# The routed expert feed-forward at the end of a fused transformer layer: order of the expert products and of the last norm steps

### Which function is being tuned?

```python
out = out.transpose(0, 2, 1, 3).reshape(b, n, HEADS * DIM_HEAD)
return ln(out @ Wout, g_out)
...
def _L0_ffn_ref(x, ln_g, ln_b, rW, rb, W1, b1, W2, b2):
    E = 8; TOP_K = 2
    z = _layernorm(x, ln_g, ln_b)
    # router: softmax(z @ rW + rb), top 2, weights divided by their sum
    # y = sum over the two chosen experts of weight * (gelu(z @ W1[e] + b1[e]) @ W2[e] + b2[e])
```

### What was edited?

- In the loop, TensorE goes through `hidden(n + 2)` and `down(n)` side by side: two products of the first, then one of the second, and so on; `flip(n + 3)` stands after the second of four column groups.
- Before the loop, TensorE, ScalarE and VectorE now finish the router and the choice of chunk 2 (its places stand in the loop's step 0), and both norms' statistics of chunk 3. On VectorE the choice, the places and the tile table of chunk 1 come ahead of the second statistics of chunk 2.
- What is left of chunk 3 stands in steps of its own: shift in step 0, turned and split in steps 1 and 2, router in 3, centred in 4, exponential in 5, choice in 6, ranks in 7, places and table in 8.
- ScalarE loads the second half's numbers in the same step as TensorE; VectorE one step later than before, and it takes the result of a tile one step later. SyncE asks for the second half's table two steps sooner.
- ScalarE and GpSimd take the weight jobs of the last row tiles sooner; the last one is copied at row tile 13 and not 17.

```diff
@@ -2167,8 +2167,6 @@
 
         jobs = [(a["L0_ffn_rW"].rearrange("(c p) e -> p c e", p=P), wr[:, HI], wr[:, LO])] + gelu_weight_jobs(a, w1, w2, 2)
         NJ = len(jobs)
-        LAST = TT + 10
-        EARLY = TT + 4
         N = 2 * NTILE
         tiles = lambda c: slice(4 * c, 4 * c + 4)
         BOUNDED = "sums of ones over two experts a row, so that a tile's expert and place are within the tables"
@@ -2230,7 +2228,7 @@
 
                 start = firsts(0)
                 for n in range(N):
-                    if n == NTILE - 5:
+                    if n == NTILE - 7:
                         following = firsts(1)
                     if n == NTILE:
                         start = following
@@ -2323,7 +2321,7 @@
                     last.then_inc(ranked, 1)
 
                 def beside(t):
-                    for c in range(TC):
+                    for c in range(2):
                         if t - 4 * c == 9:
                             turn_z(c)
                         elif t - 4 * c == 10:
@@ -2340,8 +2338,10 @@
                         pe.wait_ge(small_loaded, 80)
                         nc.tensor.transpose(ps[:, 0, 0:E * FC], b1rows[:], k.ident32[0:E * FC, 0:E * FC]).then_inc(b1_turned, 1)
                     beside(t)
-                for t in range(TT, EARLY):
-                    beside(t)
+                rank(1)
+                turn_z(2)
+                route(2)
+                rank(2)
 
                 pe.wait_ge(tab_ready, 1)
                 expert = list(experts_of_tiles(PE_ENGINE, 0))
@@ -2361,57 +2361,67 @@
                                                        k.ident16[:])
                     last.then_inc(flipped, 1)
 
-                def hidden(n):
-                    if n == 0:
+                def hidden(n, f, i):
+                    if n == 0 and f == 0 and i == 0:
                         pe.wait_ge(w_lo, NJ)
                         pe.wait_ge(o_lo, 2 * TT)
-                    pe.wait_ge(flip_copied, n + 1)
-                    if n >= 4:
-                        pe.wait_ge(full_ready, FC * (n - 3))
+                    if f == 0 and i == 0:
+                        pe.wait_ge(flip_copied, n + 1)
+                        if n >= 4:
+                            pe.wait_ge(full_ready, FC * (n - 3))
+                    x, y = PRODUCTS[i]
+                    for kc in range(KC):
+                        of = w1[:, x, kc].rearrange("p e f -> p (e f)")
+                        last = nc.tensor.matmul(ph[:, n % 4, f * P:(f + 1) * P], of[:, bass.ds(expert[n] * F + f * P, P)],
+                                                zP[:, n % 2, y, kc, :], start=(i == 0 and kc == 0),
+                                                stop=(i == 2 and kc + 1 == KC))
+                    if f + 1 == FC and i == 2:
+                        last.then_inc(hid_ready, 1)
+
+                def down(n, f, i):
+                    if f == 0 and i == 0:
+                        pe.wait_ge(lo_ready, n + 1)
+                        if n + 2 < N:
+
+                            pe.wait_ge(flip_copied, n + 3)
+                        else:
+                            pe.wait_ge(y_taken, n - 1)
+                    x, y = PRODUCTS[i]
+                    of = w2[:, y].rearrange("p m h -> p (m h)")
+                    last = nc.tensor.matmul(py[:, n % 2, 0:H], parts[:, n % 2, x, f * P:(f + 1) * P],
+                                            of[:, bass.ds(expert[n] * (FC * H) + f * H, H)],
+                                            start=(f == 0 and i == 0), stop=(f + 1 == FC and i == 2))
+                    if f + 1 == FC and i == 2:
+                        last.then_inc(down_ready, 1)
+
+                def whole(n):
                     for f in range(FC):
-                        m = 0
-                        for x, y in PRODUCTS:
-                            for kc in range(KC):
-                                of = w1[:, x, kc].rearrange("p e f -> p (e f)")
-                                last = nc.tensor.matmul(ph[:, n % 4, f * P:(f + 1) * P],
-                                                        of[:, bass.ds(expert[n] * F + f * P, P)],
-                                                        zP[:, n % 2, y, kc, :], start=(m == 0), stop=(m == 5))
-                                m += 1
-                    last.then_inc(hid_ready, 1)
-
-                def down(n):
-                    pe.wait_ge(lo_ready, n + 1)
-                    if n + 2 < N:
-
-                        pe.wait_ge(flip_copied, n + 3)
-                    else:
-                        pe.wait_ge(y_taken, n - 1)
-                    m = 0
-                    for f in range(FC):
-                        for x, y in PRODUCTS:
-                            of = w2[:, y].rearrange("p m h -> p (m h)")
-                            last = nc.tensor.matmul(py[:, n % 2, 0:H], parts[:, n % 2, x, f * P:(f + 1) * P],
-                                                    of[:, bass.ds(expert[n] * (FC * H) + f * H, H)],
-                                                    start=(m == 0), stop=(m == 3 * FC - 1))
-                            m += 1
-                    last.then_inc(down_ready, 1)
+                        for i in range(3):
+                            hidden(n, f, i)
 
                 flip(0)
                 flip(1)
-                hidden(0)
-                hidden(1)
+                whole(0)
+                whole(1)
                 flip(2)
                 for n in range(N):
                     if n + 2 == NTILE:
                         pe.wait_ge(tab_ready, 2)
                         expert += list(experts_of_tiles(PE_ENGINE, 1))
-                    if n + 2 < N:
-                        hidden(n + 2)
-                    if n + 3 < N:
-                        flip(n + 3)
-                    down(n)
-                    if n % 2 == 0 and EARLY + n // 2 < LAST:
-                        beside(EARLY + n // 2)
+                    for f in range(FC):
+
+                        for i in range(3):
+                            if n + 2 < N:
+                                hidden(n + 2, f, i)
+                            down(n, f, i)
+                        if f == 1 and n + 3 < N:
+                            flip(n + 3)
+                    if n == 1:
+                        turn_z(3)
+                    elif n == 3:
+                        route(3)
+                    elif n == 7:
+                        rank(3)
 
             @block.scalar
             def _(act):
@@ -2456,27 +2466,35 @@
                     act.wait_ge(centred, c + 1)
                     nc.scalar.activation(L, L, ACT.Exp).then_inc(exps, 1)
 
-                after = {0: 2, 2: 3, 3: 4, 4: 6, 5: 7, 7: 9, 9: 11, 11: 12, 12: 13, 13: 15, 15: 16, 17: 17}
+                after = {0: 2, 2: 3, 3: 4, 4: 6, 5: 7, 7: 9, 8: 10, 9: 12, 10: 13, 11: 14, 12: 16, 13: 17}
                 n = 0
 
                 def beside(t):
-                    for c in range(TC):
-                        if t - 4 * c in (6, 8):
+                    for c in range(3):
+                        if t - 4 * c in (6, 8) and t < 16:
                             root(2 * c + (t - 4 * c) // 8)
                             normal(2 * c + (t - 4 * c) // 8)
-                        elif t - 4 * c == 10:
+                        elif c < 2 and t - 4 * c == 10:
                             z_part(c)
                             sent_part(c)
-                        elif t - 4 * c == 11:
+                        elif c < 2 and t - 4 * c == 11:
                             exp(c)
 
-                for t in range(EARLY):
-                    if t < TT:
-                        o_part(t)
+                for t in range(TT):
+                    o_part(t)
                     beside(t)
                     while n < after.get(t, 0):
                         weight(n)
                         n += 1
+                root(5)
+                normal(5)
+                root(6)
+                z_part(2)
+                normal(6)
+                sent_part(2)
+                exp(2)
+                root(7)
+                normal(7)
 
                 act.wait_ge(tab_ready, 1)
                 expert = list(experts_of_tiles(ACT_ENGINE, 0))
@@ -2499,17 +2517,21 @@
                 flip_copy(0)
                 flip_copy(1)
                 gelu(0)
+                gelu(1)
                 flip_copy(2)
                 for n in range(N):
-                    if n + 1 == NTILE:
+                    if n + 2 == NTILE:
                         act.wait_ge(tab_ready, 2)
                         expert += list(experts_of_tiles(ACT_ENGINE, 1))
-                    if n + 1 < N:
-                        gelu(n + 1)
                     if n + 3 < N:
                         flip_copy(n + 3)
-                    if n % 2 == 0 and EARLY + n // 2 < LAST:
-                        beside(EARLY + n // 2)
+                    if n + 2 < N:
+                        gelu(n + 2)
```

(84 more changed lines are left out.)

### What did one profiled run look like?

One profiled execution on the slowest core, in us unless ns is written; L12 is line 12 of the kernel. 1 busy time (PEld: TensorE's weight loads), 2 busy tenths in 40 slices (PEclk: granted clock), 3 DMA queues, 4 the chain that ended last, 5 costly groups with the idle time before them and its releaser, 6 DMA issues. The chain is left out here.

```text
span 2021.3 us, 82376 instructions
## 1 busy us (share of the span) xinstructions
PE 1656.9 (82%) x34384; PEld 1401.4 (69%) x34384; DVE 1455.5 (72%) x3005; ACT 1195.6 (59%) x2253; POOL 1121.4 (55%) x1000
## 2 busy tenths in 40 slices
PE   4999648999999999999996228769999988658795
PEld 3555338999999999999995125547777776547684
DVE  5777647777778787788774459869999985765456
ACT  3222315777777777777772346668888875543342
POOL 1222306888788888888881104457777764533321
PEclk7999777999999999999997669889999999768898
DMA  4000253000000000000001202422111103322333
GB/s 120 0 0 0 54 118 51 12 13 12 12 12 12 12 13 17 15 5 4 4 5 51 63 6 64 95 75 63 42 55 49 42 22 113 110 75 65 101 111 126
DMA packets 113159, 91.89 MB, mean 45 GB/s; under 512 B 66624, under 2 KB 99048, under 8 KB 112728
## 3 DMA queue, kind: packets, MB, share of 16 engines
q1 hardware_dynamic: 108180, 75.45, 14.0%
q0 software_dynamic: 3744, 10.28, 1.5%
q10 hardware_dynamic: 932, 1.66, 0.6%
HBM read 59.29 MB, written 27.41 MB: 43 GB/s over the span
## 5 line engine op out<-in xcount | busy, mean ns | idle before, releaser
L1178 POOL TENSOR_TENSOR rel_probs<-rel_prob_full,rel_probs 128x512 f16<-128x512 f32 x512 | 626.2, 1253 | 183.8 <-ACT rel_prob_full L1163 144.6
L1217 DVE TENSOR_TENSOR rel_top<-rel_max_ps,rel_top 128x512 f16<-128x512 f32 x458 | 312.3, 682 | 153.9 <-PE rel_max_ps L1043 153.4
L1160 ACT ACTIVATE rel_probs<-rel_score_ps 128x512 f16<-128x512 f32 x448 | 267.8, 598 | 199.2 <-PE rel_score_ps L1043 194.2
L1961 POOL TENSOR_TENSOR heads_probs<-heads_prob_full,heads_probs 128x512 f16<-128x512 f32 (+3 forms) x256 | 248.5, 992 | 104.5 <-DVE heads_probs L1994 64.3
L1163 ACT ACTIVATE rel_prob_full<-rel_score_ps 128x512 f32<-128x512 f32 x512 | 304.0, 594 | 3.2 <-PE rel_score_ps L1043 2.1
L1043 PE MATMUL rel_score_ps<-rel_step_q_rel,RS 97*128 97x32 f16 x8192 | 288.0, 177 | 1.2 <-issue 0.7
L1043 PEld LDWEIGHTS rel_score_ps<-rel_step_q_rel,RS 97*128 97x128 f16 x8192 | 248.1, 96 | 2.4 <-issue 1.7
L1035 PE MATMUL rel_max_ps<-rel_step_q_key,KT 96*128 96x64 f16 x4192 | 211.4, 194 | 41.2 <-DVE rel_step_q_rel L1204 39.2
L1988 DVE TENSOR_TENSOR heads_biased<-heads_ps,heads_toeplitz 128x512 f32<-128x512 f32 (+3 forms) x384 | 197.7, 542 | 42.8 <-PE heads_ps L1880 41.5
L1043 PE MATMUL rel_max_ps<-rel_step_q_rel,RS 96*128 96x64 f16 x4192 | 213.2, 195 | 5.9 <-issue 5.7
L1035 PE MATMUL rel_score_ps<-rel_step_q_key,KT 96*128 96x64 f16 x4096 | 204.9, 193 | 0.5 <-issue 0.3
(11 more groups left out here) (385 smaller groups left out, 3415.0 us busy)
## 6 DMA issues: line engine op xcount, KB each, us to landing
unit_queries<-causal_QT SPq DMA_DIRECT2D x16, 512.0 KB, 4.1
heads_toeplitz<-bias_tables SPq DMA_DIRECT2D x16, 512.0 KB, 4.2
heads_q<-unit_queries SPq DMA_DIRECT2D x32, 256.0 KB, 4.4
causal_KT<-in_L_ffn_W SPq DMA_DIRECT2D x16, 512.0 KB, 3.9
Q<-query_parts SPq DMA_DIRECT2D x96, 64.0 KB, 2.8
causal_o<-expert_places SPq DMA_DIRECT2D x46, 129.5 KB, 2.1
causal_o<-expert_results SPq DMA_DIRECT2D x8, 512.0 KB, 6.0
expert_places<-blank_row SPq DMA_DIRECT2D x18, 129.5 KB
```

The lines of the kernel that those rows point to most:

```text
L1160: nc.scalar.activation(probs[:, HI, rt, :, q * LB:(q + 1) * LB], pz[:, rt % 2, :].rearrange("p (h l) -> p h l", l=LB), ACT.Exp)
L1178: nc.gpsimd.tensor_tensor(probs[:, LO, rt, :, q * LB:(q + 1) * LB], full[:, rt % 4, :].rearrange("p (h l) -> p h l", l=LB), probs[:, HI, r ...
L1217: nc.vector.tensor_tensor(top[:, u % 2, :], pm[:, rt % 2, :], top[:, u % 2, :], ALU.max).then_inc(raw_free, 1)
L1961: nc.gpsimd.tensor_tensor(probs[:, n_par(v), LO, at:at + w], full[:, m % 4, 0:w], probs[:, n_par(v), HI, at:at + w], ALU.subtract).then_in ...
```

### What were the times without the change?

| what | before |
|---|---|
| median of 3 runs | 2021.55 us (2021.28 to 2026.74) |
| the profiled execution, its time | 2023.11 us |
| its span in the profile | 2021.3 us |
| PE (TensorE) busy | 1656.9 us, 82% |
| DVE (VectorE) busy | 1455.5 us, 72% |
| ACT (ScalarE) busy | 1195.6 us, 59% |
| POOL (GpSimd) busy | 1121.4 us, 55% |
| `hidden` products, L2376, 1104 of them | 95.7 us busy |
| `down` products, L2393, 552 of them | 74.4 us busy |
| gelu, L2495, 184 of them | 53.0 us busy |

### What happened to the run time?

About level: a run takes 0.19% less time than it did.

The changed kernel took 2017.86 us (median of 20 runs, 2013.54 to 2020.15) against 2021.1 us for the kernel before in the same comparison. The ratio is 0.9981 with a 95% interval of 0.9973 to 0.999: some 4 us faster, where 12 were forecast. The profiled execution of the changed kernel took 2018.99 us, with a span of 2017.2 us (2021.3 us before).

What follows compares the result with a forecast made beforehand. TensorE's stream was taken to set the pace of the expert loop, but only in part of it. Terms 10 + 3 - 20 - 4 - 2 + 1 = -12 gave 2009 us, range 1990 to 2019.

Steps and rivals of the forecast that it cites:

- Alternation is worth nothing: Expert loop: mixing hidden and down products put at nothing, as the steady 87 ns a matmul looked like TensorE's instruction rate.
- plus 1 us at the tail: End of the expert loop: alternating the products was to add 1 us.
- the shorter distance and the falling clock: Loop: shorter hidden-to-down distance lets VectorE insertions stall TensorE and drop the clock; 3 of 30 us return, 2026 us; slower 0.12.
- Ahead of the loop plus 10 us: Before the first hidden product: 5 us for the longer chain to chunk 2's choice, 5 us for the exposed expert load.
- Earlier weight copies plus 3 us: Row tiles ahead of the loop: earlier weight copies may hold them up, plus 3 us.
- Of the 30 us lost in the loop's first 90 us 20 come back: Loop's first 90 us: chunk 3's steps stand apart, the clock stays up, about 20 of 30 us lost return.
- ScalarE's load beside TensorE's gives 4: Loop, second half's expert numbers: ScalarE loading registers beside TensorE was to give back 4 us.
- the earlier second table 2: Loop: asking for the second half's table sooner was to give back 2 us.

### Why was the prediction wrong?

Main cause. The change as a whole took 3.8 us off (ratio 0.9981). Without two of its parts it would have taken off 14.5 us by the ratio: with the weight copies and the order of the expert products put back as they were, the kernel took 2006.59 us, ratio 0.9928. What is left then is the regrouping of the norm, router, choice and place steps together with the new places of the register loads and of the second table's fetch; these were not timed apart. The alternation of the products (two of the next tiles' hidden products, then one down product) gave back 6.7 us (with the old order put back alone the ratio fell from 0.9981 to 0.9948), and the earlier weight copies 4.8 us (with these put back alone it fell to 0.9957). Alternation costs by longer waits and by the lower clock behind them: in one step of the loop it made a wait of TensorE 2.43 us long instead of 1.76, and in the 7.4 us behind the longer wait TensorE issued 69 matmuls at a granted clock of 0.58, against 101 at 1.00 behind the shorter one.

Point by point:

- Alternation is worth nothing, plus 1 us at the tail. This is the step that failed. For steady tiles it was nearly right: a stretch of 48 us of the changed kernel holds 546 matmuls, and 551 with the product order and the weight copies put back, and put alone into the kernel before it measured a ratio of 1.0005. I took this for all of it. In the changed kernel it costs 6.7 us, 5.9 of them between the first tile's result and the tenth's, in the steps in which VectorE does norm or router work. There the end of a tile's hidden products, on which gelu, halves and result hang, moves from the middle of a step to its end. That is followed through the trace for one step; for the others it is argued. The prediction named the shorter distance and the falling clock, but as a way in which the forecast could fail, and had no term for them in the sum. At the tail of the changed kernel alternation cost about 0.4 us, not 1: from the third last tile's result to the last one's it takes 4.5 us with it and 4.05 us without.
- Ahead of the loop plus 10 us for chunk 2's choice and the load of the expert numbers. Right in sum: with the weight jobs put back, this stretch was 9.7 us longer than before when the products were also in the old order, 8.7 us when they alternated. Of that 5.4 us go with the choice, for the stretch is so much shorter with the choice back in the loop. The split was not right: TensorE waited 8.7 us for the choice and only 2.1 us for the load.
- Earlier weight copies plus 3 us. Right in kind, too small: 4.8 us by the ratios, 3.9 us in the trace. One weight copy waits 3.95 us for its DMA, and the copies of the row tile stand behind it on ScalarE.
- Of the 30 us lost in the loop's first 90 us 20 come back, ScalarE's load beside TensorE's gives 4 and the earlier second table 2, 26 us in all. Without alternation the loop came out 22.6 us shorter (188.9 against 211.5 us), with it 15.9 us. The large term was right in size: from the first hidden product to the result of tile 20 it took 114.1 us before, 93.5 us with the old product order and weight places, so 20.6 us came back, and 99.2 us in the changed kernel, 14.9 us. The 30 us it was taken from were somewhat too many, as that window held 3.9 us ahead of the loop. Two of the small terms were wrong. The results of tiles 20 to 24 came 26.1 us apart before and 24.5 after, so the loads gave 1.6 us and not 4 (and with the weight copies alone put back, at the same places of the loads, it is 26.0 us, so even that is not sure); TensorE's load and VectorE's are still one after the other on the chain. And the wait for the first fetch behind the second table was 1.6 us before and 2.3 after: nothing came back there.
- The range, 1990 to 2019 us, held the time, and the direction was right. The sum, -12, came out as about -4.

The choice of chunk 2 ahead of the loop is not what ate the gain. With it back in the loop the first hidden product came 5.4 us sooner after the first projection, the loop took 7.1 us longer, and the ratio was 0.9995.

What a page of the Trainium skill says bears on the steady tile. "TensorE: Matmul & The Clock Gate", section "Back-to-back issue gap", gives about 81 ns a matmul for a sustained stream of weight loads and matmuls of 128 columns, and 56 ns for one alone. In the kernel before, 24 hidden products take 1.34 us, 56 ns each, when they come behind a slow stretch, and over a whole steady tile the mean is 87 ns, with a third of the products of 256 columns. So the traces agree in kind, and they agree with a tile that mixing the two kinds of products doesn't shorten. That the instruction stream is what sets the 87 ns was argued from this and not shown.

### What carries over to other kernels?

Where one engine feeds a ring of others (products, gelu, halves, products again), the order of two tiles' work within a step decides how much slack the ring has: finish first what the others wait for, and interleave only if a steady step shows a gap that interleaving fills. A step that is full in the steady state still has to be priced in the steps in which another engine has extra work, and a wait there by the clock behind it as well as by its own length. And work moved ahead of its DMA on an engine that also serves the critical stage is not free: the copy waits, and the stage's own copies wait behind it.

### What did the runs show of the hardware?

A subtraction of 32 columns on VectorE took 3.35 us in the changed kernel (4.90 us before), where the same instruction took 0.19 us in its two later places. It ended at 1763.15 us, right behind the second of two GpSimd subtractions. VectorE's timeline, and then GpSimd's, of the changed kernel:

```profile
1759.80 3.35 DVE L2681 TENSOR_TENSOR causal_V<-causal_V,last_col 128x32 f32<-128x32 f32 x1
```

```profile
1758.94 2.14 POOL L2546 TENSOR_TENSOR last_w<-causal_KT,last_w 128x1024 f16<-128x1024 f32 x1
1761.02 2.07 POOL L2550 TENSOR_TENSOR last_sent_rows<-acc_rows,last_sent_rows 128x1024 f16<-128x1024 f32 x1
```

The Trainium skill, "SBUF — State Buffer", section "SBUF: two separate sides", says that VectorE, in an instruction with two inputs in SBUF, and GpSimd share a pair of ports under an exclusive lock held for a whole instruction. The trace agrees: the short instruction ends only with the second of the two long ones. It stands on the path to the choice of chunk 1. It took 4.89 to 4.97 us in the four kernels with the old weight places and 3.33 to 3.35 us in the three with the earlier ones, so the earlier weight jobs also shortened this step by about 1.5 us; their cost of 4.8 us is what is left with that counted in.

Loading the second half's 23 expert numbers into an engine's registers held that engine for 4.3 to 5.0 us, about 0.2 us a number, on TensorE and on VectorE alike, and TensorE's granted clock was lower around it (0.84 over those 29 us, 0.99 over the 62 us behind them).
